# Row normalisations of a first layer's attention, from VectorE to ScalarE, with their offsets from GpSimd

## The chip, the cores and the metric

The kernel runs on 1 core of a Trainium2 chip. The metric is the device time of one execution in microseconds (us).

## What is computed

The reference is two layers over x of shape (8, 512, 256) in float32. Each is an attention block and a feed-forward block, each with a residual. The change touches two places of the first layer, both a normalisation of rows without weights:

```python
def _layernorm(x, axis=-1, eps=1e-05):
    m = jnp.mean(x, axis=axis, keepdims=True)
    v = jnp.var(x, axis=axis, keepdims=True)
    return (x - m) / jnp.sqrt(v + eps)
...
x = L0_attn_hidden_states
x = x + _L0_attn_ref(_layernorm(x, axis=-1), ...)     # gated delta rule, FIR filters of 3 and 31 taps, gates
x = x + _L0_ffn_ref(_layernorm(x, axis=-1), ...)      # 8 experts, each takes the 128 best tokens of a sequence
x = x + _L1_attn_ref(_layernorm(x, axis=-1), ...)     # linear attention, 16 heads
x = x + _L1_ffn_ref(_layernorm(x, axis=-1), ...)      # gated feed-forward, int8-like weights
```

## The kernel before

The program has four stages: `attention0` (the first layer's attention and the router's probabilities, to about 1056 us), `choose_tokens`, `experts` and `layer1`. Only `attention0` and a helper of it are changed. All data is float32, a batch is 512 tokens in 4 blocks of 128 partitions (t = 0 to 3), and there are 8 batches.

`attention0` is a software pipeline over the batches, written out by hand for each engine. The function `stages` runs `it` from 0 to 9, and for each `it` a part `join` and a part `main`. Iteration `it` works on batch b = it (projections, convolutions, the chunk matrices and their solve), on batch d = it - 1 (the rest of its solve, the scan over its four blocks, the gates' hidden layer) and on batch e = it - 2 (gating, output projection, routing). Engines run in the order of their own code and wait on semaphores; nothing reorders.

The work around the change:

- **Statistics.** At the end of `join` VectorE runs `route_stats(e)` over `xr` (the block's output rows, L498) and `norm_stats(b + 1)` over `xa` (the next batch's input rows, L347). `merge_stats` (L80 to L92) makes mean and variance + eps of the even and odd halves: `mean`, `var` for the attention, `g_mean`, `g_var` for the router.
- **Power.** GpSimd raises the variances to -0.5: `g_rstd` (L719), then in `norm_pow` `rstd` (L659). After that it runs `solve(b)`, the forward substitution of the 32x32 chunks (L676 to L687), whose result goes to memory and back into `TT` by SP's queue (L306, L311) for TensorE (L966).
- **Rows.** In `main` VectorE runs `scan(d, 0)`, then `norm_rows(nxt)` with nxt = it + 1 (`xn` from `xa`, L356) and `route_rows(e)` (`gxn` from `xr`, L508): four instructions each, one for each block of 128x256. Then two filter taps (`fir`, L383), `scan(d, 1)` and so on. `norm_rows(0)` runs ahead of the pipeline.
- **Scan.** `scan(d, t)` on VectorE makes `uadj` (L532), the state `S` or `w_tok` (L535) and `d_tok` (L537) of outputs of TensorE's `scan_ws` (L1087) and `scan_out` (L1099 to L1107). Between these TensorE does slices of the hidden layer, `hidden` (L1077). Ahead of `hidden(d, 0, 4, 6)` it waits until all filter taps of batch d are done.
- **Readers of the rows.** TensorE transposes `gxn` near the end of the same `main` (L1124), and `xn` at the start of the next `join` (L931).
- **ScalarE.** In `main` it waits for the transposed `d_tok` of each block and copies it to `dT` (L899), copies `rT` (L912) and computes the gelu (L905).
- **SP's queue.** It stores `xr` after x1 is ready, waits for the `gxn` rows and stores them (L297), then reloads `xr` (L301). The next `xa` is loaded at the head of the next iteration after the `xn` rows (L283).

Of the kernel before, what the change touches and what calls it, by code (L numbers as in the profile page):

```python
# [79 lines left out]
def merge_stats(nc, dve, stats, mean, var, done, i):  # L80


    ev, od = stats[:, :, 1], stats[:, :, 4]
    nc.vector.tensor_tensor(mean[:], ev, od, ALU.add).then_inc(done, 1)
    nc.vector.tensor_tensor(var[:, 1, :], ev, od, ALU.subtract).then_inc(done, 1)
    nc.vector.tensor_tensor(var[:, 2, :], stats[:, :, 2], stats[:, :, 5], ALU.add).then_inc(done, 1)
    dve.wait_ge(done, i * MERGE + 3)
    nc.vector.tensor_scalar(mean[:], mean[:], 0.5, None, ALU.mult).then_inc(done, 1)
    nc.vector.tensor_scalar(var[:, 2, :], var[:, 2, :], 1.0 / D, 1e-5, ALU.mult, ALU.add).then_inc(done, 1)
    nc.vector.tensor_tensor(var[:, 1, :], var[:, 1, :], var[:, 1, :], ALU.mult).then_inc(done, 1)  # L90
    dve.wait_ge(done, i * MERGE + 6)
    nc.vector.scalar_tensor_tensor(var[:, 0, :], var[:, 1, :], 0.25, var[:, 2, :], ALU.mult, ALU.add).then_inc(done, 1)  # L92
# [15 lines left out]
def attention0(nc, A, const, x_in, ps, prob, xn_dram, acc_dram, y_dram, t_dram):  # L108


    with ExitStack() as ctx:
# [27 lines left out]
        rstd, g_rstd = sb("rstd", [P, NT]), sb("g_rstd", [P, NT])  # L139
        xn, gxn = sb("xn", [P, NT, D]), sb("gxn", [P, NT, D])  # L140
# [183 lines left out]
        def _(dve):  # L324
# [18 lines left out]
            def norm_stats(b):  # L343
# [5 lines left out]
                merge_stats(nc, dve, stats, mean, var, mean_ready, b)  # L349

            def norm_rows(b):
                dve.wait_ge(mean_ready, b * MERGE + MERGE)
                dve.wait_ge(rstd_ready, b + 1)
                need(dve, xT_ps, b * 2)
                for t in range(NT):
                    nc.vector.tensor_scalar(xn[:, t, :], xa[:, t, :], mean[:, t:t + 1], rstd[:, t:t + 1],  # L356
                                            ALU.subtract, ALU.mult).then_inc(xn_ready, 1)
# [136 lines left out]
            def route_stats(e):  # L494
# [5 lines left out]
                merge_stats(nc, dve, g_stats, g_mean, g_var, g_mean_ready, e)  # L500

            def route_rows(e):
                dve.wait_ge(g_mean_ready, e * MERGE + MERGE)
                dve.wait_ge(g_rstd_ready, e + 1)
                need(dve, xn_out, 16 * e)
                need(dve, rT_ps, 2 * e)
                for t in range(NT):
                    nc.vector.tensor_scalar(gxn[:, t, :], xr[:, t, :], g_mean[:, t:t + 1], g_rstd[:, t:t + 1],  # L508
                                            ALU.subtract, ALU.mult).then_inc(g_xn_ready, 1)
# [94 lines left out]
            def main(b, d, e, nxt):  # L604
# [9 lines left out]
                if nxt is not None:  # L614
                    norm_rows(nxt)
                if e is not None:
                    route_rows(e)
# [14 lines left out]
            norm_rows(0)  # L632
# [3 lines left out]
        def _(pool):  # L636
# [20 lines left out]
            def norm_pow(b):  # L657
                pool.wait_ge(mean_ready, b * MERGE + MERGE)
                pool.tensor_tensor(rstd[:], var[:, 0, :], mhalf[:, 0:NT], ALU.pow).then_inc(rstd_ready, 1)  # L659

# [38 lines left out]
            def join(b, d, e, r):  # L699
# [17 lines left out]
                if e is not None:  # L717
                    pool.wait_ge(g_mean_ready, e * MERGE + MERGE)
                    pool.tensor_tensor(g_rstd[:], g_var[:, 0, :], mhalf[:, 0:NT], ALU.pow).then_inc(g_rstd_ready, 1)  # L719
                if b is not None and b + 1 < B:  # L720
# [11 lines left out]
        def _(act):  # L732
            act.wait_ge(loaded, 16 * NLOAD)
            nc.scalar.activation(rtau[:], rtau[:], ACT.Exp).then_inc(tau_exp, 1)

# [159 lines left out]
            def main(b, d, e, nxt):  # L895
                if d is not None:
# [16 lines left out]

            stages(join, main)
# [1079 lines left out]
```

## Time and profile before

| what | value |
|---|---|
| median of 3 runs | 2073.58 us (2069.28 to 2075.36) |
| the profiled execution | 2078.61 us |
| its span, first to last instruction | 2076.8 us |
| TensorE's granted clock, mean | 0.885 |
| busy: TensorE, VectorE, ScalarE, GpSimd | 1740.7, 1005.0, 546.5, 754.0 us |

The profile has a page of sums, and views of the trace that answer a question for a stretch of time: waits by engine, instructions in order of time, groups of equal instructions. A row's idle time is that of its engine just before the instruction, and the releaser behind the arrow is the instruction that ended it. Lines as L356 are those of the kernel before. An engine's ends are modelled for TensorE, so that neighbouring rows can overlap a little.

### The profile page before, as it was taken

Reading aid. Unit: us, or ns where it says so; the run is one execution under the profiler, and the core shown is the slowest. Engines: PE = TensorE matmul, PEld = TensorE weight load, DVE = VectorE, ACT = ScalarE, POOL = GpSimd, SP = SyncE. Lnnn points to the kernel's source line nnn. Section 1 sums busy time; section 2 is a strip of 40 time slices with the busy share of each in tenths; the row PEclk is TensorE's granted clock in tenths of the full one; section 3 lists DMA queues with packets and bytes.
Section 4 is the critical chain, followed back from the end, with each engine's and each line's share of the span. In section 5 each row is a group of like instructions: output and inputs, shape, how many; then the busy total and the mean of one; then the engine's idle time right before and its main releaser. Section 6 shows DMA issues by size and latency. Waiting matters only on the chain. (4 is left out here: it accounts for less than half of the span.)

```text
span 2076.8 us, 22850 instructions
## 1 busy us (share of the span) xinstructions
PE 1740.7 (84%) x8588; PEld 1174.7 (57%) x8588; DVE 1005.0 (48%) x2206; ACT 546.5 (26%) x1180; POOL 754.0 (36%) x948
## 2 busy tenths in 40 slices
PE   4268988797888889798727999999995899999997
PEld 2245665666565566657423666666664455555554
DVE  3437787878778687779471111111101344444332
ACT  3141523425152432512222111111111222221221
POOL 1645656374745547472202333333322111111100
PEclk9658889797978979797867999999998999999999
DMA  3010111110101111020032333223312000000000
GB/s 100 16 21 16 21 46 22 26 41 1 49 18 46 21 36 22 3 54 32 0 132 81 81 82 81 61 43 74 78 18 43 1 21 21 21 21 21 1 11 21
DMA packets 108318, 77.99 MB, mean 38 GB/s; under 512 B 57384, under 2 KB 101424, under 8 KB 108208
## 3 DMA queue, kind: packets, MB, share of 16 engines
q1 hardware_dynamic: 95920, 59.74, 10.1%
q0 software_dynamic: 12288, 16.79, 4.7%
q8 instruction: 68, 1.11, 0.2%
q14 instruction: 42, 0.34, 0.0%
HBM read 51.34 MB, written 25.17 MB: 37 GB/s over the span
## 5 line engine op out<-in xcount | busy, mean ns | idle before, releaser
L383 DVE SCALAR_TENSOR_TENSOR a_firT<-a_v_ch,a_fir_lw,a_firT 128x511 f32<-128x511 f32 (+14 forms) x480 | 358.3, 811 | 0.0
L1515 DVE TENSOR_SCALAR ex_y<-ps,gT 128x256 f32<-128x256 f32 x64 | 31.0, 484 | 409.5 <-PE ps L1470 409.5
L1470 PE MATMUL ps<-ex_w,ex_hT 128*128 128x256 f32 x1024 | 223.5, 379 | 0.0
L1459 PE MATMUL ps<-ex_xT,ex_w 128*128 128x512 f32 x512 | 222.5, 595 | 0.0
L1470 PEld LDWEIGHTS ps<-ex_w,ex_hT 128*128 128x128 f32 x1024 | 194.0, 190 | 29.5 <-issue 3.8
L1425 POOL DMA_INDIRECT acc_dram<-ex_y,idxT x64 | 100.0, 1562 | 294.5 <-DVE ex_y L1515 294.5
L1497 ACT ACTIVATE ex_hT<-ps 128x512 f32<-128x512 f32 x128 | 76.4, 597 | 368.7 <-PE ps L1459 368.7
L1459 PEld LDWEIGHTS ps<-ex_xT,ex_w 128*128 128x128 f32 x512 | 97.9, 191 | 119.9 <-issue 119.5
L685 POOL TENSOR_TENSOR a_prod<-a_Yp,a_spare 128x126 f32<-128x126 f32 (+22 forms) x248 | 139.7, 563 | 29.3 <-DMA a_Yp<-y_dram 9.8
L1077 PE MATMUL ps<-a_firT,a_w_f 128*128 128x512 f32 x256 | 133.5, 647 | 18.0 <-DVE a_firT L383 18.0
L687 POOL TENSOR_TENSOR a_spare<-a_spare,a_prod 128x126 f32<-128x126 f32 (+22 forms) x248 | 121.5, 490 | 19.4
L947 PE MATMUL ps<-a_xT,a_w_qkv 128*128 128x512 f32 x192 | 103.6, 691 | 12.0 <-DVE a_hidT L427 12.0
L1620 DVE TENSOR_TENSOR l_hT<-ps,l_gs 128x512 f32<-128x512 f32 x48 | 33.2, 692 | 138.0 <-PE ps L1833 138.0
L1840 PE MATMUL ps<-wd,l_hT 128*128 128x256 f32 x384 | 88.4, 381 | 6.3 <-DVE l_hT L1620 6.3
L1828 PE MATMUL ps<-l_fT,wg 128*128 128x512 f32 x192 | 92.1, 603 | 0.7 <-ACT l_fT L1786 0.7
L1833 PE MATMUL ps<-l_fT,wu 128*128 128x512 f32 x192 | 90.3, 592 | 0.0
L899 ACT ACTIVATE a_dT<-ps 128x256 f32<-128x256 f32 x32 | 12.3, 383 | 290.0 <-PE ps L1116 290.0
L1416 POOL DMA_INDIRECT ex_xg<-xn_dram,idxT x64 | 61.4, 959 | 72.3 <-POOLq L67 53.1
L1840 PEld LDWEIGHTS ps<-wd,l_hT 128*128 128x128 f32 x384 | 71.3, 190 | 21.7 <-DVE l_hT L1620 12.9
L1077 PEld LDWEIGHTS ps<-a_firT,a_w_f 128*128 128x128 f32 x256 | 47.1, 205 | 53.8 <-issue 34.3
L947 PEld LDWEIGHTS ps<-a_xT,a_w_qkv 128*128 128x128 f32 x192 | 41.1, 225 | 58.3 <-issue 45.1
L1077 PE MATMUL ps<-a_xT,a_w_f 128*128 128x512 f32 x128 | 70.6, 691 | 0.0
(275 smaller groups left out, 3037.7 us busy)
## 6 DMA issues: line engine op xcount, KB each, us to landing
ex_w<-in_L_ffn_w SPq DMA_DIRECT2D x16, 1024.0 KB, 8.6
a_xa<-in_L_attn_hidden_states SPq DMA_DIRECT2D x8, 512.0 KB, 4.0
a_xr<-in_L_attn_hidden_states SPq DMA_DIRECT2D x8, 512.0 KB, 4.7
a_Yp<-y_dram SPq DMA_DIRECT2D x16, 256.0 KB, 3.8
acc_dram<-a_xr SPq DMA_DIRECT2D x8, 512.0 KB, 4.4
xn_dram<-a_gxn SPq DMA_DIRECT2D x8, 512.0 KB, 3.2
l_xw<-acc_dram SPq DMA_DIRECT2D x8, 512.0 KB, 3.9
out<-l_xw SPq DMA_DIRECT2D x8, 512.0 KB, 2.9
```

The lines of the kernel that those rows point to most:

```text
L383: nc.vector.scalar_tensor_tensor(out[:, kind, c, s:], v, w[:, c, n - 1 - s:n - s], out[:, kind, c, s:], ALU.mult, ALU.add).then_inc(fir_st ...
L685: pool.tensor_tensor(m, spread(Yp[:, k + 1:32, k], 1, c), spread(Tp[:, 0:c, k], 2, r), ALU.mult).then_inc(solved, 1)
L687: pool.tensor_tensor(Tp[:, 0:c, k + 1:32], Tp[:, 0:c, k + 1:32], m, ALU.add).then_inc(solved, 1)
L947: ins = mm(bank(PROJ_BANK[m]), w_qkv[:, c, m * P:(m + 1) * P], xT[b % 2][:, c, :], start=c == 0, stop=c == DB - 1)
L1077: ins = mm(bank(2 + m), w_f1[:, c, m * P:(m + 1) * P], gate_in[c], start=c == 0, stop=c == 7)
L1425: pool.indirect_dma_start(acc_dram[:, :], bass.IndirectOffsetOnAxis(idxT[:, r:r + 1], 0), y[e % 2][:, n, :], None, compute_op=ALU.add).the ...
L1459: ins = nc.tensor.matmul(ps[:, n % 4, :], w1[j][:, c, f * P:(f + 1) * P], xT[j][:, c, half * 512:(half + 1) * 512], start=c == 0, stop=c = ...
L1470: ins = nc.tensor.matmul(dn_slot(n), hT[half][:, f, (n % 4) * CAP:(n % 4 + 1) * CAP], w2[j][:, f, :], start=f == 0, stop=f == FB - 1)
L1497: nc.scalar.activation(hT[half][:, f, :], ps[:, n % 4, :], ACT.Gelu).then_inc(up_ready, 1)
L1828: ins = mm(bank(4 + m % 2), wg[:, c, m * P:(m + 1) * P], fT[:, c, :], start=c == 0, stop=c == DB - 1)
L1833: ins = mm(bank(6 + m % 2), wu[:, c, m * P:(m + 1) * P], fT[:, c, :], start=c == 0, stop=c == DB - 1)
L1840: ins = mm(bank(4 + t, 0, D), hT[:, m, t * P:(t + 1) * P], wd[:, m, :], start=m == 0, stop=m == HB - 1)
```

## The change

The two functions of row instructions leave VectorE's code. On ScalarE each row block is one activation with the function Identity, out = scale * in + bias, with scale = rstd and bias = -mean * rstd. The bias comes from GpSimd, which multiplies after the power (`shift`, `g_shift`). So that the sign needs no instruction, `merge_stats` halves the sum of means with -0.5 and `mean` holds the negative mean. On ScalarE `main` begins with `route_rows(e)` and `norm_rows(nxt)`. The power and the product count on one semaphore, which therefore counts 2 for each batch.

```diff
--- before.py
+++ after.py
@@ -77,7 +77,7 @@
 MERGE = 7
 
 
-def merge_stats(nc, dve, stats, mean, var, done, i):
+def merge_stats(nc, dve, stats, mean, var, done, i, half=0.5):
 
 
     ev, od = stats[:, :, 1], stats[:, :, 4]
@@ -85,7 +85,7 @@
     nc.vector.tensor_tensor(var[:, 1, :], ev, od, ALU.subtract).then_inc(done, 1)
     nc.vector.tensor_tensor(var[:, 2, :], stats[:, :, 2], stats[:, :, 5], ALU.add).then_inc(done, 1)
     dve.wait_ge(done, i * MERGE + 3)
-    nc.vector.tensor_scalar(mean[:], mean[:], 0.5, None, ALU.mult).then_inc(done, 1)
+    nc.vector.tensor_scalar(mean[:], mean[:], half, None, ALU.mult).then_inc(done, 1)
     nc.vector.tensor_scalar(var[:, 2, :], var[:, 2, :], 1.0 / D, 1e-5, ALU.mult, ALU.add).then_inc(done, 1)
     nc.vector.tensor_tensor(var[:, 1, :], var[:, 1, :], var[:, 1, :], ALU.mult).then_inc(done, 1)
     dve.wait_ge(done, i * MERGE + 6)
@@ -137,6 +137,7 @@
         mean, g_mean = sb("mean", [P, NT]), sb("g_mean", [P, NT])
         var, g_var = sb("var", [P, 3, NT]), sb("g_var", [P, 3, NT])
         rstd, g_rstd = sb("rstd", [P, NT]), sb("g_rstd", [P, NT])
+        shift, g_shift = sb("shift", [P, NT]), sb("g_shift", [P, NT])
         xn, gxn = sb("xn", [P, NT, D]), sb("gxn", [P, NT, D])
         xT = [sb(f"xT{j}", [P, DB, L]) for j in range(2)]
         k_ch = sb("k_ch", [P, DB, L])
@@ -346,15 +347,7 @@
                 for t in range(NT):
                     nc.vector.bn_stats(stats[:, t, :], xa[:, t, :]).then_inc(stat_done, 1)
                 dve.wait_ge(stat_done, b * NT + NT)
-                merge_stats(nc, dve, stats, mean, var, mean_ready, b)
-
-            def norm_rows(b):
-                dve.wait_ge(mean_ready, b * MERGE + MERGE)
-                dve.wait_ge(rstd_ready, b + 1)
-                need(dve, xT_ps, b * 2)
-                for t in range(NT):
-                    nc.vector.tensor_scalar(xn[:, t, :], xa[:, t, :], mean[:, t:t + 1], rstd[:, t:t + 1],
-                                            ALU.subtract, ALU.mult).then_inc(xn_ready, 1)
+                merge_stats(nc, dve, stats, mean, var, mean_ready, b, -0.5)
 
             def conv(b, m):
 
@@ -497,16 +490,7 @@
                 for t in range(NT):
                     nc.vector.bn_stats(g_stats[:, t, :], xr[:, t, :]).then_inc(g_stat, 1)
                 dve.wait_ge(g_stat, e * NT + NT)
-                merge_stats(nc, dve, g_stats, g_mean, g_var, g_mean_ready, e)
-
-            def route_rows(e):
-                dve.wait_ge(g_mean_ready, e * MERGE + MERGE)
-                dve.wait_ge(g_rstd_ready, e + 1)
-                need(dve, xn_out, 16 * e)
-                need(dve, rT_ps, 2 * e)
-                for t in range(NT):
-                    nc.vector.tensor_scalar(gxn[:, t, :], xr[:, t, :], g_mean[:, t:t + 1], g_rstd[:, t:t + 1],
-                                            ALU.subtract, ALU.mult).then_inc(g_xn_ready, 1)
+                merge_stats(nc, dve, g_stats, g_mean, g_var, g_mean_ready, e, -0.5)
 
             def route_scores(e):
 
@@ -611,10 +595,6 @@
 
                 if d is not None:
                     scan(d, 0)
-                if nxt is not None:
-                    norm_rows(nxt)
-                if e is not None:
-                    route_rows(e)
                 if d is not None:
                     fir(d, FIR_EARLY + 36, FIR_EARLY + 38)
                     scan(d, 1)
@@ -629,7 +609,6 @@
                     route_scores(e)
 
             norm_stats(0)
-            norm_rows(0)
             stages(join, main)
 
         @block.gpsimd
@@ -657,6 +636,8 @@
             def norm_pow(b):
                 pool.wait_ge(mean_ready, b * MERGE + MERGE)
                 pool.tensor_tensor(rstd[:], var[:, 0, :], mhalf[:, 0:NT], ALU.pow).then_inc(rstd_ready, 1)
+                pool.wait_ge(rstd_ready, 2 * b + 1)
+                pool.tensor_tensor(shift[:], mean[:], rstd[:], ALU.mult).then_inc(rstd_ready, 1)
 
             def o_pow(e, p):
                 pool.wait_ge(so_ready, e * 6 + 3 * p + 3)
@@ -717,6 +698,8 @@
                 if e is not None:
                     pool.wait_ge(g_mean_ready, e * MERGE + MERGE)
                     pool.tensor_tensor(g_rstd[:], g_var[:, 0, :], mhalf[:, 0:NT], ALU.pow).then_inc(g_rstd_ready, 1)
+                    pool.wait_ge(g_rstd_ready, 2 * e + 1)
+                    pool.tensor_tensor(g_shift[:], g_mean[:], g_rstd[:], ALU.mult).then_inc(g_rstd_ready, 1)
                 if b is not None and b + 1 < B:
                     norm_pow(b + 1)
 
@@ -732,6 +715,22 @@
         def _(act):
             act.wait_ge(loaded, 16 * NLOAD)
             nc.scalar.activation(rtau[:], rtau[:], ACT.Exp).then_inc(tau_exp, 1)
+
+            def norm_rows(b):
+                act.wait_ge(rstd_ready, 2 * b + 2)
+                act.wait_ge(xa_in, 16 * (b + 1))
+                need(act, xT_ps, b * 2)
+                for t in range(NT):
+                    nc.scalar.activation(xn[:, t, :], xa[:, t, :], ACT.Identity, bias=shift[:, t:t + 1],
+                                         scale=rstd[:, t:t + 1]).then_inc(xn_ready, 1)
+
+            def route_rows(e):
+                act.wait_ge(g_rstd_ready, 2 * e + 2)
+                need(act, xn_out, 16 * e)
+                need(act, rT_ps, 2 * e)
+                for t in range(NT):
+                    nc.scalar.activation(gxn[:, t, :], xr[:, t, :], ACT.Identity, bias=g_shift[:, t:t + 1],
+                                         scale=g_rstd[:, t:t + 1]).then_inc(g_xn_ready, 1)
 
             def tap3(b, m):
 
@@ -893,6 +892,10 @@
                     wT_out(d, 3)
 
             def main(b, d, e, nxt):
+                if e is not None:
+                    route_rows(e)
+                if nxt is not None:
+                    norm_rows(nxt)
                 if d is not None:
                     for t in range(NT):
                         act.wait_ge(dT_ps, d * 4 + t + 1)
@@ -911,6 +914,7 @@
                     act.wait_ge(rT_ps, e * 2 + c + 1)
                     nc.scalar.activation(rT[:, c, :], bank(7), ACT.Copy).then_inc(rT_ready, 1)
 
+            norm_rows(0)
             stages(join, main)
 
         @block.tensor
```

VectorE, `main` of it = 5, before: behind `scan(d, 0)` stand both groups of rows, then two taps and `scan(d, 1)`.

```order
L383 SCALAR_TENSOR_TENSOR a_firT<-a_v_ch,a_fir_lw,a_firT 128x488 x2
L535 TENSOR_TENSOR a_S<-ps,const 128x256
L537 TENSOR_TENSOR a_d_tok<-ps,a_rs 128x256
L356 TENSOR_SCALAR a_xn<-a_xa,a_mean,a_rstd 128x256 x4
L508 TENSOR_SCALAR a_gxn<-a_xr,a_g_mean,a_g_rstd 128x256 x4
L383 SCALAR_TENSOR_TENSOR a_firT<-a_v_ch,a_fir_lw,a_firT 128x487 x2
L532 TENSOR_TENSOR a_uadj<-ps,a_uadj 128x256
L535 TENSOR_TENSOR a_w_tok<-ps,const 128x256
L537 TENSOR_TENSOR a_d_tok<-ps,a_rs 128x256
```

VectorE at the same place, with the change (lines of the changed file; L376 are the taps, L516 to L521 the scan).

```order
L376 SCALAR_TENSOR_TENSOR a_firT<-a_v_ch,a_fir_lw,a_firT 128x488 x2
L519 TENSOR_TENSOR a_S<-ps,const 128x256
L521 TENSOR_TENSOR a_d_tok<-ps,a_rs 128x256
L376 SCALAR_TENSOR_TENSOR a_firT<-a_v_ch,a_fir_lw,a_firT 128x487 x2
L516 TENSOR_TENSOR a_uadj<-ps,a_uadj 128x256
L519 TENSOR_TENSOR a_w_tok<-ps,const 128x256
L521 TENSOR_TENSOR a_d_tok<-ps,a_rs 128x256
```

The eight row instructions are gone, and the taps and `uadj` follow `d_tok` at once.

ScalarE, end of `join` and start of `main` in the same iteration, before.

```order
L799 ACTIVATE a_w_tok<-ps 128x256
L800 ACTIVATE a_uadj<-ps 128x256
L799 ACTIVATE a_w_tok<-ps 128x256
L800 ACTIVATE a_uadj<-ps 128x256
L804 ACTIVATE a_nwT<-ps 128x256 x2
L899 ACTIVATE a_dT<-ps 128x2x128 x4
```

ScalarE with the change.

```order
L798 ACTIVATE a_w_tok<-ps 128x256
L799 ACTIVATE a_uadj<-ps 128x256
L798 ACTIVATE a_w_tok<-ps 128x256
L799 ACTIVATE a_uadj<-ps 128x256
L803 ACTIVATE a_nwT<-ps 128x256 x2
L732 ACTIVATE a_gxn<-a_xr,a_g_shift,a_g_rstd 128x256 x4
L724 ACTIVATE a_xn<-a_xa,a_shift,a_rstd 128x256 x4
L902 ACTIVATE a_dT<-ps 128x2x128 x4
```

The rows stand ahead of the `dT` copies, `gxn` first.

GpSimd from the last power of the norms of q and k in `join` on, before.

```order
L667 TENSOR_TENSOR a_rs<-a_ss,const 128x16 x2
L719 TENSOR_TENSOR a_g_rstd<-a_g_var,const 128x4
L659 TENSOR_TENSOR a_rstd<-a_var,const 128x4
L676 MEMSET a_spare 128x512
L679 MEMSET a_spare 64x16 x2
```

GpSimd with the change.

```order
L648 TENSOR_TENSOR a_rs<-a_ss,const 128x16 x2
L700 TENSOR_TENSOR a_g_rstd<-a_g_var,const 128x4
L702 TENSOR_TENSOR a_g_shift<-a_g_mean,a_g_rstd 128x4
L638 TENSOR_TENSOR a_rstd<-a_var,const 128x4
L640 TENSOR_TENSOR a_shift<-a_mean,a_rstd 128x4
L657 MEMSET a_spare 128x512
L660 MEMSET a_spare 64x16 x2
```

A multiplication of four columns stands behind each power, the second one ahead of the solve.

## Rows read from the trace of the kernel before

**Rows 1.** The page, busy us of each engine with its share of the span.
```profile
PE 1740.7 (84%) x8588; PEld 1174.7 (57%) x8588; DVE 1005.0 (48%) x2206; ACT 546.5 (26%) x1180; POOL 754.0 (36%) x948
```

**Rows 2.** Table of waits, TensorE, 0 to 1075 us: us in total, times, longest.
```profile
PE ps L966 <- DMA a_TT<-t_dram: 38.7, 1, 38.7
...
PE ps L1077 <- DVE a_firT L383: 18.0, 8, 2.5
...
PE ps L931 <- DVE a_xn L356: 13.3, 2, 7.1
...
PE ps L1124 <- DVE a_gxn L508: 5.4, 1, 5.4
...
PE ps L1099 <- DVE a_uadj L532: 2.6, 5, 0.6
```

**Rows 3.** Timeline, VectorE, it = 5: start, us, instruction, [idle before <- releaser].
```profile
653.52 1.52 DVE L356 TENSOR_SCALAR a_xn<-a_xa,a_mean,a_rstd 128x256 f32<-128x256 f32 x4
...
654.96 1.79 DVE L508 TENSOR_SCALAR a_gxn<-a_xr,a_g_mean,a_g_rstd 128x256 f32<-128x256 f32 x4
...
658.29 0.41 DVE L532 TENSOR_TENSOR a_uadj<-ps,a_uadj 128x256 f32<-128x256 f32 x1
...
659.58 0.42 DVE L535 TENSOR_TENSOR a_w_tok<-ps,const 128x256 f32<-128x256 f32 x1 [0.87 <-PE ps L1099]
...
668.81 4.12 DVE L383 SCALAR_TENSOR_TENSOR a_firT<-a_v_ch,a_fir_lw,a_firT 128x484 f32<-128x484 f32 x5
```

**Rows 4.** Timeline, TensorE, it = 5.
```profile
658.85 0.68 PE L1099 MATMUL ps<-a_uadj,a_k_tok 128*128 128x128 f32 x4 [0.55 <-DVE a_uadj L532]
...
672.99 3.50 PE L1077 MATMUL ps<-a_firT,a_w_f 128*128 128x512 f32 x4 [2.34 <-DVE a_firT L383]
```

**Rows 5.** Timeline, VectorE, it = 7.
```profile
890.25 1.47 DVE L508 TENSOR_SCALAR a_gxn<-a_xr,a_g_mean,a_g_rstd 128x256 f32<-128x256 f32 x4
...
897.72 0.42 DVE L535 TENSOR_TENSOR a_w_tok<-ps,const 128x256 f32<-128x256 f32 x1 [3.68 <-PE ps L1099]
```

**Rows 6.** Timeline, TensorE, it = 7 and it = 8.
```profile
911.11 3.34 PE L1077 MATMUL ps<-a_firT,a_w_f 128*128 128x512 f32 x4 [2.33 <-DVE a_firT L383]
...
995.65 1.98 PE L1077 MATMUL ps<-a_firT,a_w_f 128*128 128x512 f32 x4 [1.46 <-DVE a_firT L383]
```

**Rows 7.** Timeline, ScalarE, it = 5.
```profile
656.62 0.38 ACT L899 ACTIVATE a_dT<-ps 128x256 f32<-128x256 f32 x1 [12.79 <-PE ps L1116]
```

**Rows 8.** Timeline, GpSimd, it = 5, the two powers.
```profile
645.14 1.01 POOL L719 TENSOR_TENSOR a_g_rstd<-a_g_var,const 128x4 f32<-128x4 f32 x1 [16.75 <-DVE a_g_var L92]
...
648.54 1.43 POOL L659 TENSOR_TENSOR a_rstd<-a_var,const 128x4 f32<-128x4 f32 x1 [2.39 <-DVE a_var L92]
```

**Rows 9.** Groups of ScalarE: shapes, count | busy us, mean ns | idle before.
```profile
L1798 ACT ACTIVATE l_k<-l_k,l_rk 128x256 f32<-128x256 f32 x32 | 13.5, 496 | 1.7 <-POOL l_rk L1750 1.7
...
L739 ACT ACTIVATE a_v_ch<-ps,a_conv_w 128x512 f32<-128x512 f32 x16 | 11.1, 693 | 32.2 <-PE ps L947 32.2
...
L819 ACT ACTIVATE a_xT<-ps 128x512 f32<-128x512 f32 x16 | 8.9, 596 | 43.9 <-PE ps L931 43.9
```

**Rows 10.** Timeline, GpSimd, it = 0: the first solve.
```profile
70.59 9.74 POOL L685 TENSOR_TENSOR a_prod<-a_Yp,a_spare 128x31 f32<-128x31 f32 x1 [3.09 <-DMA a_Yp<-y_dram]
...
108.89 0.22 POOL L685 TENSOR_TENSOR a_prod<-a_Yp,a_spare 128x16 f32<-128x16 f32 x1
...
109.19 0.23 POOL L687 TENSOR_TENSOR a_spare<-a_spare,a_prod 128x16 f32<-128x16 f32 x1
```

**Rows 11.** Timeline, SP's queue, it = 5.
```profile
691.74 1.92 SPq L311 DMA_DIRECT2D a_TT<-t_dram  x4
```

**Rows 12.** Timeline, TensorE, it = 6: the first reader of TT.
```profile
703.55 2.11 PE L966 MATMUL ps<-a_TT,a_Y 32*32 32x32 f32 x64
```

**Rows 13.** Timeline, VectorE: the first rows and the last.
```profile
21.09 1.38 DVE L356 TENSOR_SCALAR a_xn<-a_xa,a_mean,a_rstd 128x256 f32<-128x256 f32 x4 [1.20 <-POOL a_rstd L659]
...
1044.13 1.38 DVE L508 TENSOR_SCALAR a_gxn<-a_xr,a_g_mean,a_g_rstd 128x256 f32<-128x256 f32 x4 [1.18 <-POOL a_g_rstd L719]
```


## The prediction

> **What bounds the kernel now.** I read the page's table of busy time first. TensorE is busy for 84% of the span and VectorE, from which the change takes work, for 48% [rows 1]: what the change is worth depends on where TensorE waits for VectorE, and not on VectorE's sum. So next I read the table of waits for TensorE over the first layer's attention (0 to 1075 us), where all of the change lies. Of its lines four can be touched [rows 2]; a fifth is used in Part 3. TensorE waits 18.0 us in 8 waits for the last filter tap of an iteration (L383), 2.6 us in 5 waits for `uadj` (L532), and 13.3 us in 2 waits and 5.4 us in 1 for the normalised rows themselves.
>
> Then I took the timelines of one steady iteration, the one with it = 5, engine by engine. The moved work stands on VectorE from 653.52 to 656.75 us: four instructions for `xn` in 1.52 us and four for `gxn` in 1.79 us [rows 3]. Two filter taps and `uadj` for block 1 follow, and `uadj` ends at 658.70. TensorE starts its block 1 at 658.85 after 0.55 us of idle time, so it was done with `hidden(3, 0, 2)` at 658.30 [rows 4]. That is the wait which the moved work lengthens directly. The larger wait, 2.34 us before L1077 at 672.99, is 16 us later.
>
> **Part 1: eight instructions leave VectorE, in the loop.** They take 1.52 + 1.79 = 3.3 us. Without them `uadj` ends near 655.4, ahead of TensorE's 658.30, so the wait of 0.55 us goes. What is late next is TensorE itself, which is busy without a gap up to 658.30. There are 5 such waits with 2.6 us in sum [rows 2], in the iterations with it = 2 to 6, the only ones in which VectorE had both groups of rows and filter taps around them. **Gain: 2.6 us.**
>
> The remaining 2.7 us of each 3.3 us don't reach the filter wait. After `uadj` VectorE waits for TensorE: 0.87 us before `w_tok` at 659.58, since this is the output of TensorE's block 1 [rows 3]. It waits again in block 2, and only after block 2's `d_tok` come the five taps (4.12 us from 668.81) for which TensorE then waits. The taps follow an output of TensorE, so if TensorE moves up by 0.55 us, they do too, and the wait keeps its 2.34 us. VectorE's saved time lands as idle time before 659.58. The trace has a test of this: at it = 7 there are no rows of a next batch, VectorE does only the `gxn` rows (1.47 us), it idles 3.68 us at the same place instead of 0.87, and TensorE's filter wait is 2.33 us [rows 5, 6]. VectorE had 1.8 us less to do and the wait did not change. **Gain there: 0.**
>
> **Part 2: the rows on ScalarE, in the loop.** ScalarE sits idle for 12.79 us up to 656.62, when it copies the first `dT` block [rows 7]. The new rows fit in front: `g_rstd` is there at 646.15 and `rstd` at 649.97 [rows 8]. The nearest row for one instruction is L1798, SBUF to SBUF, 128x256, with a scale from a pointer: 496 ns [rows 9]; four of them, overlapping, are 4 x 0.42 = 1.7 us (its 13.5 us busy for 32). A bias from a pointer comes on top. A pointer for the scale costs 693 - 596 = 97 ns on 128x512 (L739 against L819) [rows 9]; taking the same for the bias, one is 0.59 us and four are 1.7 + 4 x 0.1 = 2.1 us. So `gxn` ends near 648.6 and `xn` near 652.4, which is 4.2 us before ScalarE is wanted. The cover is this idle time. If it were gone, each us beyond it would delay the `dT` copies. Readers of the rows come much later: both are done before 656.7, when VectorE had them so far. The function is no new table: the built order has as many table loads as before. **Cost: 0.**
>
> The two transfers behind them on SP's queue (`gxn` to memory, then the next `xr`) start earlier, behind the `Yp` loads and the store of `xr` that are already issued. They end where nothing on the path is in flight. The reload of `xa` waits in the same queue behind the solve's transfers and does not move. **0.**
>
> **Part 3: two multiplications on GpSimd, in the loop.** `g_shift` falls into the 2.39 us for which GpSimd waits before the `rstd` at 648.54 [rows 8]. `shift` stands before the solve and delays it. No row shows a 128x4 multiplication. The nearest is the solve's smallest one, 128x16, at 0.22 us, and the instruction that waits for its result starts 0.30 us after it (108.89 to 109.19) [rows 10]. The far bound is the power on the same 128x4 shape, 1.01 to 1.43 us [rows 8]. I take 0.3 us, since it is the same kind of work. Behind the solve are the transfers of `t_dram` and `TT`. The last `TT` transfers are issued from 691.74 for 1.92 us, so they land by about 696, and TensorE reads `TT` at 703.55 without waiting [rows 11, 12]. Some 7 us of slack hide even 1.43 us. In the first iteration TensorE does wait for the solve, 38.7 us long [rows 2], but GpSimd there waits 3.09 us for the `Yp` transfer in front of the solve [rows 10], which hides the multiplication too. **Cost: 0.**
>
> **Part 4: both ends of the pipeline.** At batch 0 and at the last batch's routing (`gxn` of e = 7) nothing runs beside the rows: power, rows, TensorE. VectorE needs 1.38 us for four rows in both places [rows 13], and TensorE waits for it: the one wait for `gxn` of 5.4 us and, of the two for `xn`, the first, 7.1 us [rows 2]. The other wait for `xn`, at it = 1, lies ahead of the 38.7 us wait and costs nothing. Each end gets 0.3 us for the multiplication and 2.1 - 1.38 = 0.7 us for the rows, so 1.0 us. **Cost: 2 x 1.0 = 2.0 us.** Bounds: from below 0.3 + (1.7 - 1.38) = 0.6 us an end, if the bias pointer is free; from above 1.43 + 0.1 for the multiplication and 4 x 0.69 - 1.38 = 1.4 us if four don't overlap and each costs as much as L739, 2.9 us an end.
>
> The page "ScalarE: Activation LUTs" of the Trainium skill, section "Rules for kernel authors", speaks against this change: it puts additions and multiplications on VectorE. The section on table loads gives 186 ns + 0.833 ns a column, 93 ns more for each pointer and 93 ns of overlap, which makes 0.59 us for one and 2.1 us for four, as the rows do. By that rule the change costs what Part 4 says and gains nothing, +2.0 us; the trace shows why it is not the whole, since VectorE's rows stand in front of `uadj` and ScalarE's in an idle stretch.
>
> **The sum.** -2.6 + 2.0 = -0.6 us. The profiled execution took 2078.6 us (span 2076.8), which gives 2078.0. It is 5 us above the median of the runs, 2073.58, and the change is the same for both: **2073.0 us**. With the bounds of Part 4 the sum runs from -1.4 to +3.2 us, or 2072.2 to 2076.8. Medians wander too: the three runs before lie between 2069.3 and 2075.4. About 0.3%, or 6.2 us, is what a measurement of this kernel can tell from no change.
>
> **Rivals.**
> (A) The filter wait goes with the 3.3 us. It would be the case if VectorE ran unbroken from the rows to the last tap. Then 18.0 us less the 1.46 us at it = 8, so 16.5 us, would vanish, with the slow matmuls behind it: four take 3.50 us behind a wait of 2.34 us and 1.98 us behind the wait of 1.46 us [rows 4, 6], 1.5 us in 7 iterations, 10.5 us. With the 2.6 and the 2.0 us: -28, so 2046 us. For it speaks the size of VectorE's filter work, against it the idle time before 659.58 and the iteration it = 7 [rows 3, 5, 6]. Chance 0.05.
> (B) TensorE's clock, to the better. Behind 2.34 us of waiting the matmuls run at about half speed and behind 1.46 us not. If the filter wait falls below a point between these, since the taps meet less of GpSimd's work (five take 4.12 us beside it), the 1.5 us of 7 iterations go: -11, so 2062 us. Chance 0.03.
> (C) The same clock, to the worse, and slower than before. If in the new order TensorE keeps half speed longer behind the filter wait, or gets a new wait as long as that one, each iteration pays one more stretch of 1.5 us and its wait of up to 2.3 us, in 7 iterations 10 to 27 us: near 2088. It decides from a wait of about 2.3 us on; below 1.5 us the trace shows no slow matmuls. Against it: the order on TensorE is unchanged and the only wait that alters is one that goes. Chance 0.04.
> (D) ScalarE is late for `dT`. From 4.2 us more than I gave its rows and GpSimd's multiplication, TensorE's block 1 transposes hold up the chain; 1 us over that point in 7 iterations is +7, so 2080 us. It would need rows three times as slow as L1798. Chance 0.02.
> (E) The ends cost their upper bound and the loop gains less than 2.6: up to 2077 us, within 0.3%. Chance 0.08.
>
> **How the numbers follow.** The forecast, 2073.0 us, has 0.78. With (E) the chance of no change within 0.3% is 0.86. Faster is (A) and (B), 0.08, slower (C) and (D), 0.06. The range for 8 in 10 holds the forecast and (E), with the bounds of the sum and the 3 us by which medians wander on both sides: 2068 to 2079 us.
>
> **What the changed profile should show.** The wait for `uadj` before L1099 gone from TensorE's table; the waits before L1077 still 8, near 18 us in sum; VectorE's busy time down by about 25 us (3.3 us or less in each of 8 iterations) and its idle time before `w_tok` up by 2.5 to 3 us; ScalarE's rows near 0.6 us each, ended before 653 us of the same iteration; each end about 1 us longer. I am wrong if the filter wait shrinks, if TensorE waits at a new place, or if table loads are added.

## The result: 0.4 to 0.6% faster, and the profile after

Run beside the kernel before, the changed kernel took 2066.45 us (median; 2063.0 to 2069.9) against 2074.96, a ratio of 0.9959 with a 95% interval of 0.9942 to 0.9975. In a second comparison it took 2065.42 against 2078.64, 0.9936 (0.9918 to 0.9955). So it gains 8 to 13 us where the forecast had 0.6, and the time lies 1.5 us under the range. Single executions of the kernel before lie between 2068.5 and 2082.1 us in these two comparisons, so what follows rests on medians and on traces, never on one time.

The profiled execution of the change has a span of 2061.2 us against 2076.8. The table of waits of TensorE over 0 to 1075 us, to be held against [rows 2]:

```profile
PE ps L970 <- DMA a_TT<-t_dram: 34.1, 1, 34.1
...
PE ps L1081 <- DVE a_firT L376: 18.7, 8, 2.6
...
PE ps L935 <- ACT a_xn L724: 15.3, 2, 7.9
...
PE ps L1128 <- ACT a_gxn L732: 6.3, 1, 6.3
```

The wait for `uadj` is gone from it. The filter wait is what it was, 18.7 us in 8 for 18.0 us in 8. The waits for the rows are a little longer. The prediction had no change for the first line, but the one wait for the solve's result fell from 38.7 to 34.1 us.

ScalarE's rows and GpSimd's multiplications are as priced. The timeline of ScalarE in it = 4 (start, us, instruction, idle time before it):

```profile
519.63 2.08 ACT L732 ACTIVATE a_gxn<-a_xr,a_g_shift,a_g_rstd 128x256 f32<-128x256 f32 x4 [2.63 <-POOL a_g_shift L702]
523.64 2.08 ACT L724 ACTIVATE a_xn<-a_xa,a_shift,a_rstd 128x256 f32<-128x256 f32 x4 [1.93 <-POOL a_shift L640]
529.17 0.38 ACT L902 ACTIVATE a_dT<-ps 128x256 f32<-128x256 f32 x1 [3.46 <-PE ps L1120]
```

Four take 2.08 us, and ScalarE still idles 3.46 us ahead of the first `dT` copy. On GpSimd the product takes 0.20 to 0.40 us in the rows read (0.20 for `g_shift` and 0.40 for `shift` in it = 4).

What the table of waits cannot show is seen in the windows, one for each iteration, cut where TensorE starts the transposes of `xn`. The columns are us, then TensorE's busy time and count, its weight loads, VectorE, ScalarE, GpSimd, the granted clock, and the DMA's share and GB/s. The kernel before, it = 1 and it = 3 to 5:

```profile
68.13:219.37 151.24, 98.20 (x589) 67.14 (x590) 84.22 (x139) 38.82 (x82) 90.20 (x147) 0.73 0.07 15
...
337.88:457.39 119.51, 101.95 (x654) 71.79 (x653) 92.53 (x180) 42.63 (x95) 67.83 (x97) 0.83 0.12 31
457.39:576.88 119.49, 101.96 (x655) 71.84 (x654) 92.55 (x180) 42.63 (x95) 67.80 (x97) 0.83 0.12 30
576.88:696.36 119.48, 101.94 (x655) 71.85 (x653) 92.60 (x180) 42.62 (x95) 67.84 (x97) 0.83 0.12 29
```

And the changed kernel, it = 1 and it = 3 to 6:

```profile
68.67:214.11 145.44, 96.42 (x588) 65.91 (x589) 77.95 (x128) 40.81 (x86) 88.67 (x150) 0.75 0.08 15
...
332.17:451.54 119.37, 101.82 (x655) 71.70 (x654) 88.47 (x172) 46.84 (x103) 67.99 (x99) 0.83 0.12 30
451.54:566.57 115.03, 97.43 (x654) 68.46 (x653) 88.04 (x172) 46.77 (x103) 66.38 (x98) 0.87 0.11 27
566.57:683.73 117.16, 98.32 (x655) 68.41 (x653) 88.80 (x172) 46.77 (x103) 68.94 (x102) 0.85 0.13 32
683.73:803.09 119.36, 101.80 (x654) 71.66 (x653) 88.46 (x172) 46.86 (x103) 67.99 (x99) 0.83 0.12 30
```

In this execution of the kernel before, each of these iterations takes 119.5 us. After, they take 119.4, 115.0, 117.2, 119.4 us. TensorE's instructions are the same, and its busy time for these 654 matmuls falls from 101.9 to 97.4 us where the granted clock is 0.87 instead of 0.83. The wait for `uadj` can explain 0.55 us of an iteration, and here are up to 4.5.

Where in the iteration the time goes is seen in the 25 us that begin 55 us after the start of it = 4, and in the 5 us that begin 95 us after it. Before:

```profile
512.39:537.39 25.00, 19.81 (x99) 13.84 (x98) 20.33 (x54) 7.67 (x27) 8.14 (x18) 0.80 0.22 54
552.39:557.39 5.00, 3.90 (x7) 1.82 (x8) 3.77 (x7) 0.13 (x1) 4.37 (x9) 0.66 0.00 0
```

And with the change:

```profile
506.54:531.54 25.00, 19.69 (x111) 12.94 (x109) 19.02 (x49) 11.96 (x35) 9.61 (x22) 0.93 0.35 95
546.54:551.54 5.00, 5.00 (x24) 3.09 (x23) 2.44 (x5) 0.38 (x1) 4.30 (x10) 1.00 0.00 0
```

TensorE's clock has two levels, 1.2 and 2.4 GHz, and a granted clock of 0.66 or 0.80 is a mix of them. In the same 25 us TensorE is busy as long and does 111 matmuls instead of 99, because it is at the lower level for less of the time.

Of the 15.6 us between the two profiled executions 5.8 lie in it = 1, 4.5 in it = 4, 2.3 in it = 5, 0.1 to 0.5 in each of it = 2, 3 and 6, 1.4 in it = 7 to the end of the stage, and 1.5 behind the attention. Ahead of it = 1 the changed kernel is 0.5 us later.

### The profile page after: what moved, and what is told of

The parts are those of the page before. It is cut to its first block and busy times, and to the rows that moved or that the text cites. A ratio compares the mean times of both kernels' runs of the same rounds, so it can differ in the third digit from the quotient of the medians.

```text
span 2061.2 us, 22858 instructions
## 1 busy us (share of the span) xinstructions
PE 1723.8 (84%) x8588; PEld 1160.8 (56%) x8588; DVE 974.4 (47%) x2142; ACT 579.8 (28%) x1244; POOL 754.0 (37%) x964
## 5 line engine op out<-in xcount | busy, mean ns | idle before, releaser
L376 DVE SCALAR_TENSOR_TENSOR a_firT<-a_v_ch,a_fir_lw,a_firT 128x511 f32<-128x511 f32 (+14 forms) x480 | 351.7, 797 | 0.0
L1463 PEld LDWEIGHTS ps<-ex_xT,ex_w 128*128 128x128 f32 x512 | 97.6, 191 | 119.5 <-issue 119.2
L1081 PE MATMUL ps<-a_firT,a_w_f 128*128 128x512 f32 x256 | 132.0, 641 | 18.7 <-DVE a_firT L376 18.7
L668 POOL TENSOR_TENSOR a_spare<-a_spare,a_prod 128x126 f32<-128x126 f32 (+22 forms) x248 | 124.0, 500 | 19.4
```

What stands on the lines that cost most here:

```text
L376: nc.vector.scalar_tensor_tensor(out[:, kind, c, s:], v, w[:, c, n - 1 - s:n - s], out[:, kind, c, s:], ALU.mult, ALU.add).then_inc(fir_st ...
L668: pool.tensor_tensor(Tp[:, 0:c, k + 1:32], Tp[:, 0:c, k + 1:32], m, ALU.add).then_inc(solved, 1)
L1081: ins = mm(bank(2 + m), w_f1[:, c, m * P:(m + 1) * P], gate_in[c], start=c == 0, stop=c == 7)
L1463: ins = nc.tensor.matmul(ps[:, n % 4, :], w1[j][:, c, f * P:(f + 1) * P], xT[j][:, c, half * 512:(half + 1) * 512], start=c == 0, stop=c = ...
```

## The experiments

Two theories were set against the sum of parts. **A1**: VectorE's taps at it = 0 keep GpSimd's first multiplication waiting, and they start 3.2 us earlier with the change. **A2**: TensorE's slow stretches depend on how the loop lies in time against the chip's clock decisions; the loop before repeats the same bad position in each iteration, and an iteration of another length leaves it.

**Both kernels once more.** The first question is whether one trace of each was luck.

> The kernel before once more, for a second trace. Theory A (the clock of TensorE falls at the same places because 119.5 us iterations repeat): the iterations with it = 3 to 6 again take 119.4 to 119.6 us each with 101.9 us of TensorE busy, and the ratio is 1.000. Rival B (the first trace was one draw of a random clock): the iterations differ by 2 us and more from this execution to the last one.

Measured: ratio 1.0005 (0.9991 to 1.0018), and again

```profile
337.13:456.63 119.50, 101.93 (x655) 71.81 (x653) 92.54 (x180) 42.68 (x95) 67.81 (x97) 0.83 0.12 31
456.63:576.10 119.47, 101.94 (x654) 71.86 (x653) 92.51 (x180) 42.68 (x95) 67.80 (x97) 0.83 0.12 30
576.10:695.57 119.47, 101.97 (x655) 71.87 (x654) 92.50 (x180) 42.69 (x95) 67.79 (x97) 0.83 0.12 29
```

> The changed kernel once more. Theory A: ratio 0.996 again, the first solve again ends some 3 us earlier, and the iterations again differ among themselves (115 to 119.4 us), not necessarily at the same it. Rival B (chance): the ratio comes nearer to 1.000, by the sum of parts it should be 0.998 to 1.000 (-2.6 - 3.2 + 1.7 us = -4.1 us).

Measured: ratio 0.9936 (0.9918 to 0.9955), and the windows of it = 3 to 6:

```profile
337.57:452.61 115.04, 97.42 (x655) 68.45 (x653) 88.02 (x172) 46.78 (x103) 66.36 (x98) 0.87 0.11 28
452.61:569.77 117.16, 98.33 (x654) 68.40 (x653) 88.22 (x172) 46.77 (x103) 69.08 (x102) 0.85 0.14 31
569.77:689.13 119.36, 101.81 (x654) 71.70 (x653) 88.44 (x172) 46.85 (x103) 67.97 (x99) 0.83 0.13 31
689.13:804.17 115.04, 97.42 (x654) 68.44 (x653) 88.02 (x172) 46.77 (x103) 66.36 (x98) 0.87 0.10 28
```

In these two executions the kernel before repeats to 0.03 us. The changed one goes through the same three lengths, 115.04, 117.16 and 119.36 us, shifted by one place, and the three add up to 351.56 us both times. Neither is chance. The mean of the three is 117.2 us, 2.3 less than before, where the wait removed is 0.55. That every execution of the kernel before does so is not shown: most of its runs took 2072 to 2082 us at a mean clock of 0.882 to 0.887, but three took 2068.5 to 2070.0 us at 0.889.

The second pair of traces divides its gain in another way. At the end of it = 1 the changed kernel is 0.7 us later than the one before (219.35 against 218.68 us from the start), where it was 5.3 us earlier in the first pair, although the wait for `TT` is again shorter, 35.1 us for 38.6. In it = 0 and 1 TensorE's matmuls took 127.5 us in this execution of the changed kernel and 122.8 us in the first. In it = 2 to 6 it gains 11.5 us.

**VectorE's time in the loop put back (after_pad).**

```diff
                 if d is not None:
                     scan(d, 0)
+                    if nxt is not None:
+                        pads(0, 4)      # tensor_scalar, 128x256, of the constants into hidT
+                    if e is not None:
+                        pads(4, 8)
```

> The changed kernel with eight instructions of no use on VectorE at the old place of the rows (same shape and form, written to a tile that is free there), in all iterations with a scan; at it = 0 none. Only VectorE's time in the loop is put back. Theory A: the waits for uadj return (2.6 us) and with them iterations of 119.5 us and the clock of before; what remains is the early first solve (-3.2 us) and the dearer ends (+1.7 us): ratio 0.999 (2073 us). Rival B (every term stands for itself, no effect on the clock): only the 2.6 us come back, ratio 0.997.

Measured: ratio 0.9987 (0.9975 to 1.0000), 2075.85 us, with the wait for `uadj` back (3.2 us in 5). The windows of it = 2 to 6:

```profile
217.17:332.45 115.28, 98.34 (x654) 69.07 (x653) 90.75 (x177) 46.54 (x102) 69.16 (x102) 0.87 0.13 31
332.45:452.08 119.63, 102.01 (x654) 71.68 (x653) 92.31 (x180) 46.76 (x103) 67.89 (x99) 0.83 0.14 34
452.08:571.60 119.52, 101.97 (x654) 71.78 (x653) 92.51 (x180) 46.77 (x103) 67.94 (x99) 0.83 0.12 29
571.60:691.09 119.49, 101.94 (x654) 71.80 (x653) 92.57 (x180) 46.77 (x103) 67.94 (x99) 0.83 0.12 29
691.09:810.55 119.46, 101.97 (x654) 71.84 (x653) 92.57 (x180) 46.77 (x103) 67.94 (x99) 0.83 0.11 27
```

With the 3.3 us back on VectorE the loop falls into the old position after one iteration and stays: 119.63, 119.52, 119.49, 119.46. Rows on ScalarE and products on GpSimd are all still there, so they neither cost nor gain in the loop. The interval excludes the 0.997 of the additive rival, if only just. The comparison with the change is plainer: the changed kernel took 2065.42 us beside the same runs, so 3.2 us of waits for `uadj` came with 10.4 us. It fits A2.

**Useless work added to the kernel before (before_loc1, before_loc2).** If the position matters, making an iteration longer may make it faster.

```diff
+                if b is not None and e is not None:
+                    pads(0, 1)          # before_loc2: pads(0, 2)
                 if b is not None:
                     masked_loc(b, 1)
```

> The kernel before with one instruction of no use (0.42 us, the form of a row instruction) on VectorE in front of the second masked product (L470) in the six iterations with it = 2 to 7, where TensorE waits for that product. Theory A (the loop before is locked to a bad alignment with the clock): an iteration of another length breaks it, TensorE's busy time falls below 101.9 us in some iterations, and the total rises by less than the six times 0.38 us (2.3 us) or falls, at best to ratio 0.996. Rival B (time adds up): every iteration takes 119.86 us, ratio 1.001.

> The same with two such instructions (0.75 us an iteration). Theory A: again iterations that differ among themselves, ratio between 0.996 and 1.002. Rival B: 120.2 us each, 4.5 us in all, ratio 1.002.

Measured: 0.9981 (0.9964 to 0.9998) with one instruction and 0.9985 (0.9969 to 1.0001) with two. The windows of the first, it = 3 to 6:

```profile
334.80:451.60 116.80, 96.16 (x654) 66.61 (x653) 91.86 (x181) 42.52 (x95) 67.60 (x97) 0.88 0.13 31
451.60:570.06 118.46, 99.30 (x654) 69.27 (x653) 92.52 (x181) 42.52 (x95) 67.53 (x97) 0.86 0.14 35
570.06:686.93 116.87, 96.71 (x654) 67.70 (x653) 91.87 (x181) 42.59 (x95) 67.61 (x97) 0.87 0.10 25
686.93:806.96 120.03, 100.38 (x655) 70.07 (x654) 92.49 (x181) 42.62 (x95) 67.87 (x97) 0.84 0.13 31
```

TensorE waits longer for `loc` (19.4 and 21.3 us in 6 waits for 17.5) and also for `uadj` (4.3 and 4.4 us in 5 for 2.6). And yet three of these iterations are 1 to 2.7 us shorter, because the same matmuls take 96 to 99 us instead of 101.9; the fourth is 0.5 us longer, with 100.4 us of matmuls. With two instructions all four are shorter: 117.15, 118.69, 117.08 and 118.63 us. The additive rival has 119.86 us for each, and 1.001 and 1.002 for the ratios, which both intervals exclude. This is the plainest evidence for A2: nothing was saved here, and no time was lost. That time was won is clear of noise only for one instruction, and barely, and the profiled execution, 2070.0 us, is one of the fastest of its ten (median 2075.69).

**The first solve (taps0_thin).** In [rows 10] GpSimd's first multiplication of the solve takes 9.74 us. The instruction behind it, of the same size, takes 0.25:

```profile
80.40 0.25 POOL L687 TENSOR_TENSOR a_spare<-a_spare,a_prod 128x31 f32<-128x31 f32 x1
```

In this experiment 16 of the first batch's 20 early taps work on one column, so it leaves out part of the filter's result:

```diff
+                        if b == 0 and k < FIR_EARLY:
+                            nc.vector.scalar_tensor_tensor(out[:, kind, c, s:s + 1], v[:, 0:1], ...)
+                            continue
```

> The kernel before, but the first batch's early filter taps (16 of 20 instructions at it = 0, those that add) work on one column instead of about 510, so part of the filter's result is left out. Theory A1 (GpSimd's first multiplication of the solve cannot get at its data while VectorE runs its taps back to back): that multiplication takes 0.3 us instead of 9.74, the wait for TT shrinks from 38.7 to some 29 us, ratio 0.9955. Rival B1 (the 9.74 us are GpSimd's own, a first call, or a late transfer of Yp): it keeps 7 us or more, the wait for TT stays near 38 us, ratio 1.000.

Measured: ratio 0.9943 (0.9925 to 0.9961), a little better than expected, with one iteration of 115.3 us (it = 2) in the trace. GpSimd's first two instructions of the solve, and the wait for `TT`:

```profile
69.07 0.25 POOL L689 TENSOR_TENSOR a_prod<-a_Yp,a_spare 128x31 f32<-128x31 f32 x1 [3.22 <-DMA a_Yp<-y_dram]
69.39 0.25 POOL L691 TENSOR_TENSOR a_spare<-a_spare,a_prod 128x31 f32<-128x31 f32 x1
```

```profile
PE ps L970 <- DMA a_TT<-t_dram: 30.2, 1, 30.2
```

9.74 us became 0.25, and the wait for `TT` is 8.5 us shorter. The instruction was held by VectorE's taps and needed almost no time itself. In the changed kernel it takes 7.30 us and ends at 77.10, and the taps, started 3.2 us earlier, end at 76.99. In the kernel before both end 3.2 us later, the taps at 80.21 and the multiplication at 80.33:

```profile
69.80 7.30 POOL L666 TENSOR_TENSOR a_prod<-a_Yp,a_spare 128x31 f32<-128x31 f32 x1 [2.49 <-DMA a_Yp<-y_dram]
```

```profile
70.33 6.66 DVE L376 SCALAR_TENSOR_TENSOR a_firT<-a_v_ch,a_fir_lw,a_firT 128x510 f32<-128x510 f32 x10
```

```profile
73.55 6.66 DVE L383 SCALAR_TENSOR_TENSOR a_firT<-a_v_ch,a_fir_lw,a_firT 128x510 f32<-128x510 f32 x10
```

**Only the rows of it = 0 (it0_only).** All other rows are again on VectorE.

```diff
+XN_ACT = (1,)           # batches whose xn rows ScalarE makes
+GXN_ACT = ()            # the same for gxn
...
+                if nxt is not None and nxt not in XN_ACT:      # VectorE, behind scan(d, 0)
+                    norm_rows(nxt)
+                if e is not None and e not in GXN_ACT:
+                    route_rows(e)
```

> The changed kernel with all rows put back on VectorE but those of it = 0 (batch 1); GpSimd's multiplications stay. Theory A: the first solve ends 3.1 us earlier and the wait for TT shrinks by 3 to 4 us, the iterations from it = 3 on take 119.5 us as before, the ends cost at most 0.5 us each for the multiplication: ratio 0.9985 to 0.9990. Rival B (the first solve's gain is given back in it = 1): ratio 1.000, and it = 1 as long as before (151 us).

Measured: ratio 0.9987 (0.9973 to 1.0001), a wait for `TT` of 34.2 us, and 119.4 to 119.5 us for it = 3 to 6. The two gains separate: this edit has the earlier solve and none of the loop's. In its trace it = 1 is 145.65 us for 151.24, of which the earlier solve is about half. The ratio alone would not tell 2.7 us from nothing; the wait and the window do.

**Only the router's rows (gxn_only).**

```diff
+XN_ACT = ()
+GXN_ACT = (0, 1, 2, 3, 4, 5, 6)
```

> Of the change only the rows of the router (gxn of e = 0 to 6) go to ScalarE; all xn rows and the last gxn stay on VectorE. So 1.8 us leave VectorE in an iteration instead of 3.3, and none ahead of the first taps. Theory A (the gain in the loop is the 0.55 us wait for uadj and the alignment with the clock that goes with it): the wait for uadj is gone all the same, iterations from it = 3 on average 117 to 118 us, the wait for TT stays at 38 to 39 us: ratio 0.994 to 0.997. Rival B (the loop's gain goes with the time taken from VectorE): half of it, ratio 0.997 to 0.998, iterations near 118.5 us.

Measured: ratio 0.9948 (0.9931 to 0.9965), the wait for `TT` 39.1 us, no wait for `uadj`, and

```profile
335.91:455.27 119.36, 101.81 (x654) 71.70 (x653) 90.53 (x176) 44.76 (x99) 67.90 (x99) 0.83 0.12 30
455.27:570.31 115.04, 97.44 (x654) 68.47 (x653) 89.64 (x176) 44.70 (x99) 66.34 (x98) 0.87 0.11 28
570.31:687.39 117.08, 97.61 (x655) 67.29 (x654) 90.00 (x176) 44.65 (x99) 68.89 (x102) 0.87 0.13 31
```

Half of the work moved gives the whole effect in the loop, with the same lengths. So the 3.3 us are not what counts. Taking away the late `uadj` is enough here. The late solve stays, and so does its wait.

**The ends (ends_dve).** Rows of batch 0 and the last `gxn` back on VectorE, the rest as in the change.

```diff
+XN_ACT = (1, 2, 3, 4, 5, 6, 7)
+GXN_ACT = (0, 1, 2, 3, 4, 5, 6)
```

> The changed kernel with only the rows of the two ends (batch 0's xn, the last batch's gxn) back on VectorE. Theory A: each end is 0.7 us shorter than with the change, the loop as with the change: 1.4 us, ratio 0.993 (the change had 0.9936 beside the same runs of before). Rival B (the ends do not matter, or the start's shift moves the clock's pattern): the same ratio as the change or a loop with other iterations.

Measured: ratio 0.9932 (0.9912 to 0.9952), where the change had 0.9936. The two cannot be told apart by time. In the trace TensorE's wait for the last `gxn` is 5.7 us instead of 6.3, as the rows' price has it. The loop has other lengths than with the change: 113.9, 117.1, 119.1, 119.3 and 116.7 us for it = 2 to 6. So the three lengths are not the only ones, and the start of the program can move them.

**A better kernel (ends_late).** If the taps hold GpSimd's solve, they should stand elsewhere. This is ends_dve with the first batch's early taps moved:

```diff
-                k = [FIR_EARLY]
+                k = [0 if d == 0 else FIR_EARLY]
...
+                    if d == 0:
+                        if not k[0]:
+                            dve.wait_ge(solved, NSOLVE)
+                        n += late       # 13, 3 and 4 at three of the calls
...
                 def more(n):
-                    if b is not None:
+                    if b is not None and b > 0:
```

> The kernel ends_dve, in which VectorE holds back the first batch's 20 early taps until GpSimd's first solve has ended (it = 1), where it has idle time. Theory A: GpSimd's first multiplication takes 0.3 us instead of 7.3, the first solve ends some 7 us earlier than in ends_dve, and up to 2 us of that is given back by taps that now stand ahead of the convolutions of it = 1: total 5 to 7 us below ends_dve, ratio 0.990 to 0.991. Rival B (the solve is slowed as much by taps at any other place, or they delay it = 1 in full): ratio 0.993 as ends_dve, it = 1 as long as there (148.7 us).

Measured: 2057.16 us against 2080.41, ratio 0.9885 (0.9868 to 0.9901). The wait for `TT` is 26.7 us and it = 1 is 6.1 us shorter than in ends_dve (148.68):

```profile
68.33:210.89 142.56, 100.39 (x588) 68.84 (x589) 86.04 (x135) 40.81 (x86) 83.41 (x152) 0.73 0.08 16
```

This is the fastest kernel of the study, 8 to 9 us below the change by the medians, which were not all taken side by side. Below ends_dve 5 to 7 us were expected, and it is 7.7 us by the medians and 9.8 by the ratios. GpSimd's first multiplication takes 0.25 us here as in taps0_thin, with nothing left out, so the cause of the late solve does not rest on the thinned taps.

## Why the prediction was wrong, point by point

- **The waits for uadj.** Right: 5 waits, 2.6 us, gone.
- **"The wait keeps its 2.34 us."** Right as a wait: 18.7 us in 8. VectorE's idle time before `w_tok` rose from 0.87 to 2.90 us, as said.
- **Rows on ScalarE, products on GpSimd, no cost in the loop.** Right: 2.08 us for four against 2.1, 0.20 to 0.40 us for the product against 0.3, and after_pad shows that they cost nothing there. VectorE's busy time fell by 30.6 us for the 25 said; 6.6 of them are taps, which now take 351.7 us in all for 358.3.
- **The signs of being wrong.** None of the three came: the filter wait did not shrink, TensorE has no new wait of note, and the table loads are 28 as before. All three look at waits and loads, and the gain of the loop lies in busy time.
- **The ends.** Right in size: TensorE's first wait for rows is 7.9 us for 7.1 and its last 6.3 for 5.4, 0.9 us each against 1.0. In the second pair of traces the first is 7.7 for 7.4.
- **"Cost: 0" for the first iteration.** Here a term was missing. [rows 10] was read for the 3.09 us of waiting in front of the multiplication, and the 9.74 us that it takes stood in the same row, unread. The working counted the `xn` rows of it = 0 as time that nobody waits for. They stood ahead of the taps, the taps ahead of GpSimd, and GpSimd's solve ahead of the 38.7 us wait. Missed: 2.7 us, of which 1.2 are VectorE's wait for `rstd` and 1.5 the rows. From the end of `norm_stats` to the end of the held multiplication it is 14.9 us in both traces of the kernel before and 12.2 us in both of the changed one. The solve's end itself moved by 3.1 us in the first pair of traces (109.4 to 106.3 us) and by 1.9 in the second, since it = 0 did not begin and run alike.
- **"Gain: 2.6 us" for the loop.** This is the step that failed most. Each matmul was given the same duration in the new order. Removing 0.55 us took the loop out of a position in which each iteration had the same slow matmuls. An iteration is on average 1.8 to 2.8 us shorter (117.7 and 116.6 us for it = 3 to 6 of two executions, 119.5 before). With it = 2, which gains only 0.2 to 0.5 us, the five iterations are 7.5 and 11.5 us shorter, where 2.6 was forecast.
- **Rival B** had the clock "to the better" with 0.03, with the wrong mechanism: a filter wait that falls below a point between 1.46 and 2.34 us. The wait did not fall, and its length does not decide; that answers rival C's point of about 2.3 us too. In the changed kernel the same four matmuls behind 2.31 us of waiting take 1.98 us in it = 4 and 3.58 us in it = 5:

```profile
544.72 1.98 PE L1081 MATMUL ps<-a_firT,a_w_f 128*128 128x512 f32 x4 [2.31 <-DVE a_firT L376]
```

```profile
660.18 3.58 PE L1081 MATMUL ps<-a_firT,a_w_f 128*128 128x512 f32 x4 [2.31 <-DVE a_firT L376]
```

Nor were these four the only slow matmuls: in it = 5 of the kernel before the granted clock is 0.50 from 611.88 to 621.88 us, and TensorE is busy for 8.2 of these 10 us.

The corrected sum is -2.6 - 2.7 + 1.8 = -3.5 us, and 5 to 9 us of the loop from the clock, 8 to 12 us in all. The two comparisons have 8.5 and 13.2. That they agree so well is in part luck: outside of the loop, too, the traces differ by some us in the time of the same matmuls, in it = 1 above all. What the clock gives in one execution is not fixed to a us, since the loop may enter at any of its lengths.

What stays open: why the loop before settles. after_pad and taps0_thin both have one short iteration (115.3 us) and then approach 119.46 us, so the wait for `uadj` seems to pull the loop into the slow position. It is not enough for that alone, since before_loc1 and before_loc2 have this wait and do not settle. That was seen and not taken apart. That the slow stretches follow the loop's position in time is the reading which fits all runs, but no run moves the position and nothing else. The page "TensorE: Matmul & The Clock Gate" of the Trainium skill says in Part 1 that the monitor behind the clock runs freely and does not restart with a kernel; the slow stretches that wander in one kernel and stand still in another agree with it, and no run here shows the monitor itself.

## What to carry to other kernels

When a row of one engine takes many times its neighbours' time, ask which engine next to it is running without a gap, and what releases it: the cost of an instruction ahead of that engine's work can sit on a path that the table of waits does not connect with it. And when a loop's iterations are equal to a hundredth of a us with TensorE's clock below full, no term may be taken as additive: compare TensorE's busy time for the same matmuls, take a second trace, and try a small useless delay. In before_loc1 it changed the same matmuls by 1.6 to 5.8 us an iteration, which no additive reckoning gives.

## What the runs showed of the hardware

- VectorE's filter taps, each with two inputs from SBUF, ran back to back at 0.66 us each and kept one GpSimd multiplication of 0.25 us waiting for 9.74 us, over some 14 of them. The page "SBUF — State Buffer" of the Trainium skill, section "SBUF: two separate sides", says that such an instruction holds the shared ports against GpSimd for its whole length. The row agrees for one tap; that GpSimd does not get in between two taps is more than it says. Later in the solve GpSimd does get in: beside three taps of the changed kernel its multiplication of 128x110 takes 0.76 us at 84.96 and 0.44 us at 98.01. Why the first one fares differently stays open.
- The same loop of 654 matmuls took 101.9 us of TensorE's time at a mean granted clock of 0.83 and 96.2 to 97.4 us at 0.87 to 0.88, with the same instructions. In before_loc1 the rest of the iteration was longer than before (20.6 us for 17.6), in it = 4 of the changed kernel as long (17.6).
- Four matmuls of 128x512 took 1.98 us behind one wait of 2.31 us and 3.58 us behind another of 2.31 us in the same kernel.
- An activation of 128x256 with scale and bias from pointers took 589 ns, and four in a row 2.08 us.
